# Expert stages with their inner activations in place in PSUM, and the splitting work dealt out anew

**Profiler page.** The page is one execution under the profiler, slowest core; times in us unless marked ns, Lnnn a source line. Parts: engine busy times, 40 slices in busy tenths (PEclk is TensorE's granted clock), DMA queues, the critical chain, the costliest instruction groups (busy, mean ns, idle before and its releaser), DMA issues.

```text
span 772.3 us, 8624 instructions
## 1 busy us (share of the span) xinstructions
PE 654.3 (85%) x2736; PEld 514.4 (67%) x2736; DVE 667.2 (86%) x830; ACT 394.6 (51%) x648; POOL 504.1 (65%) x323
## 2 busy tenths in 40 slices
PE   5778999999996999999626878778776899999996
PEld 3446888788874777777425767667665667777774
DVE  5969999679998879999699999999997768888885
ACT  3424555666663656655366756656511544444441
POOL 0956778999995557775038877677651546666653
PEclk9869999999998699999855555555555699999999
DMA  9800000000005000006052000000000000000000
GB/s 324 245 29 0 1 1 0 1 1 1 0 1 203 16 1 1 0 1 204 15 34 31 20 22 10 22 20 11 21 11 4 0 1 0 1 0 1 1 1 28
DMA packets 33974, 24.86 MB, mean 32 GB/s; under 512 B 18068, under 2 KB 26432, under 8 KB 33412
## 3 DMA queue, kind: packets, MB, share of 16 engines
q1 hardware_dynamic: 33780, 23.53, 11.0%
q10 hardware_dynamic: 144, 0.72, 0.2%
HBM read 22.85 MB, written 1.40 MB: 31 GB/s over the span
## 4 chain that ended last, share of the span: by engine, by line
PE 46%; DVE 36%; issue 13%; ACT 2%; POOL 1%; DMA 1%; DVEq 0%; POOLq 0%
PE ps L1299 12%; PE ps L1301 11%; PE ps L1300 11%; DVE hh L967 6%; DVE sc L1093 4%; DVE att L1110 4%; DVE mx L804 3%; PE ps L1382 3%; DVE own L1085 2%; DVE ctxoT L1097 2%; DVE gated L931 2%; PE ps L1327 2%; DVE accT L940 1%; PE ps L1282 1%; DVE prodn L1075 1%
## 5 line engine op out<-in xcount | busy, mean ns | idle before, releaser
L434 POOL TENSOR_TENSOR hl<-hraw,hh 128x512 fp32r<-128x512 f32 x80 | 116.0, 1451 | 103.4 <-DVE hh L967 103.4
L472 POOL TENSOR_TENSOR pTl<-pT,pTh 128x512 fp32r<-128x512 f32 (+1 forms) x102 | 159.6, 1588 | 25.4 <-ACT pTh L597 16.1
L870 DVE TENSOR_TENSOR xn<-xn,pT 128x512 f32<-128x512 f32 x100 | 132.0, 1320 | 18.1 <-ACT pT L596 12.3
L596 ACT ACTIVATE pT<-ps 128x512 f32<-128x512 f32 (+1 forms) x102 | 61.0, 598 | 74.6 <-PE ps L1382 71.5
L967 DVE CAST hh<-hraw 128x512 fp32r<-128x512 f32 x128 | 91.2, 722 | 4.5 <-ACT hraw L654 4.4
L501 POOL TENSOR_TENSOR steps<-hat,sc 128x1920 f32<-128x1920 f32 x16 | 54.6, 3413 | 42.0 <-DVE sc L1117 41.7
L1299 PE MATMUL ps<-lnTl,wh 128*128 128x512 f32 x192 | 78.8, 410 | 3.2 <-DVE hraw L1266 2.2
L735 ACT ACTIVATE sg<-ps,late 128x512 f32<-128x512 f32 x64 | 43.9, 689 | 72.8 <-PE ps L1301 72.8
L408 POOL TENSOR_TENSOR wl<-w,wh 128x512 fp32r<-128x512 f32 x40 | 57.9, 1458 | 30.7 <-ACT wh L609 30.7
L1301 PE MATMUL ps<-lnTh,wh 128*128 128x512 f32 x192 | 77.4, 403 | 0.0
L1300 PE MATMUL ps<-lnTh,wl 128*128 128x512 f32 x192 | 77.4, 403 | 0.0
(11 more groups left out here) (198 smaller groups left out, 1552.0 us busy)
## 6 DMA issues: line engine op xcount, KB each, us to landing
w<-in_w SPq DMA_DIRECT2D x3, 2048.0 KB, 9.8
ctxT<-in_ctxT SPq DMA_DIRECT2D x3, 1024.0 KB, 9.9
vwin<-window_values SPq DMA_DIRECT2D x16, 192.0 KB, 3.0
late<-in_late SPq DMA_DIRECT2D x1, 1040.5 KB, 12.8
early<-in_early ACTq DMA_DIRECT2D x1, 705.5 KB, 6.1
xres<-in_x SPq DMA_DIRECT2D x1, 512.0 KB, 5.6
window_values<-vst SPq DMA_DIRECT2D x1, 512.0 KB
out_x<-xres SPq DMA_DIRECT2D x2, 256.0 KB, 2.4
```

The source lines that it names most:

```text
L434: pool.tensor_tensor(hl[:, n % 2, c, :], hraw[:, c, :], hh[:, n % 2, c, :].bitcast(F32), ALU.subtract).then_inc(s_hlp, 1)
L472: pool.tensor_tensor(pTl[0:n, j % NPB, :], pT[0:n, j % NPB, :], pTh[0:n, j % NPB, :].bitcast(F32), ALU.subtract).then_inc(s_pl, 1)
L596: act.activation(pT[0:n, j % NPB, :], ps[0:n, j % 3, :], ACT.Exp).then_inc(s_p, 1)
L870: dve.tensor_tensor(dst, dst, pT[0:n, j % NPB, :], ALU.add).then_inc(s_sum, 1)
```

**Starting point.**

| what | value |
| --- | --- |
| time, median of 3 runs | 775.39 us (773.53 to 781.24) |
| span of the profiled execution | 772.3 us |
| expert stage of layer 0 | about 262 to 365 us of the span |
| expert stage of layer 1 | about 615 to 765 us of the span |
| PE busy, window 300 to 320 / 660 to 680 us | 19.52 / 19.00 of 20 us |
| DVE busy, same windows | 19.80 / 16.45 us |
| ACT busy, same windows | 12.18 / 8.35 us |
| POOL busy, same windows | 14.62 / 12.88 us |
| granted TensorE clock in both windows | 1.00 |

**Computes.**

```python
# layer 0 (the reference gathers by expert; the kernel computes all tokens, with a gate of zero where an expert is not taken)
h = _gelu(jnp.einsum('ecd,edf->ecf', xg, w1) + b1[:, None, :])
y = jnp.einsum('ecf,efd->ecd', h, w2) + b2[:, None, :]
wy = y * g[..., None]
...
# layer 1
for e in range(W1.shape[0]):
    h = jax.nn.silu(xt @ W1[e] + b1[e]) * (xt @ W2[e] + b2[e])
    y = y + (h @ W3[e] + b3[e]) * cw[:, e:e + 1]
```

**Patch.** The activations stay in PSUM: gelu writes over the up product, and in layer 1 the multiplication writes over the linear branch, in banks 2 to 5, while the gate branch has banks 0 and 1 of its own and a semaphore of its own. The high half is cast by ScalarE, one chunk later than the activation (in layer 0 VectorE casts chunk 0 of each step); every low half is made by VectorE. GpSimd casts the weights from the down weights of expert 1 on, as well as making their low halves. The loop of ScalarE in layer 1, not shown, is turned in the same way as that of layer 0. The gated product is written over its bank and added from there, so the next user of the bank waits for the sum (`s_acc`) where it waited for the product (`s_comb`).

```diff
...
@@ -293,7 +291,25 @@
         MATS = [[(w1_0, 0), (w2_0, 2)], [(w1_1, 0), (w2_1, 1), (w3_1, 2)]]
 
         UPS, DOWN = slice(0, -1), slice(-1, None)
-        VECTOR_LOWS = [[0, 2], [0]]
+        def sg_bank(k):
+
+            return k % 2
+
+        def hidden_bank(layer, k):
+
+            return k % FC if layer == 0 else 2 + k % 4
+
+        def high_by_vector(layer, k):
+
+            return layer == 0 and k % FC == 0
+
+        def highs_done(layer, k):
+
+            if high_by_vector(layer, k):
+                return s_hhv, k // FC + 1
+            if layer == 0:
+                return s_hha, k - k // FC
+            return s_hha, STEPS * (FC - 1) + k + 1
 
         def raw_bank(h, r):
 
...
@@ -408,6 +416,16 @@
                     pool.tensor_tensor(wl[:, e % 2, at, :], flat(w, e), wh[:, e % 2, at, :].bitcast(F32),
                                        ALU.subtract).then_inc(s_wl, 1)
 
+            def split_weights(layer, e, part):
+
+                if e >= 2 and part == UPS:
+                    pool.wait_ge(s_up, layer * CHUNKS + NH * (e - 1) * FC)
+                if e >= 2 and part == DOWN:
+                    pool.wait_ge(s_dn, layer * STEPS + NH * (e - 1))
+                for w, at in MATS[layer][part]:
+                    pool.tensor_copy(wh[:, e % 2, at, :], flat(w, e)).then_inc(s_wh, 1)
+                low_weights(layer, e, part)
+
             def expert_rows(layer):
 
                 b2 = la("b3_1" if layer else "b2_0")[0:E, :]
@@ -424,17 +442,11 @@
                 low_weights(layer, 0, DOWN)
                 low_weights(layer, 1, UPS)
                 expert_rows(layer)
-                for n in range(STEPS):
-                    e, h = divmod(n, NH)
-                    if h == 1 and e + 1 < E:
-                        low_weights(layer, e + 1, DOWN)
-                    for c in range(FC):
-                        if c not in VECTOR_LOWS[layer]:
-                            pool.wait_ge(s_hh, layer * CHUNKS + n * FC + c + 1)
-                            pool.tensor_tensor(hl[:, n % 2, c, :], hraw[:, c, :], hh[:, n % 2, c, :].bitcast(F32),
-                                               ALU.subtract).then_inc(s_hlp, 1)
-                    if h == 1 and e + 2 < E:
-                        low_weights(layer, e + 2, UPS)
+                for e in range(E):
+                    if e + 1 < E:
+                        split_weights(layer, e + 1, DOWN)
+                    if e + 2 < E:
+                        split_weights(layer, e + 2, UPS)
 
             pool.memset(keyT[:, LEAD - 1:LEAD], 0.0)
             pool.memset(zrow[:], 0.0).then_inc(s_kz, 1)
...
@@ -628,6 +636,17 @@
 
                 act.wait_ge(s_gB, layer * STEPS + n + 1)
                 act.copy(gB[:, n % 2, :], ps[:, GATE_BANK[layer] + n % 2, :]).then_inc(s_gBs, 1)
+
+            def high_hidden(layer, k):
+
+                n, c = divmod(k, FC)
+                if layer == 0:
+                    act.wait_ge(s_act, k + 1)
+                else:
+                    act.wait_ge(s_h, k + 1)
+                if n >= 2:
+                    act.wait_ge(s_dn, layer * STEPS + n - 1)
+                act.copy(hh[:, n % 2, c, :], ps[:, hidden_bank(layer, k), :]).then_inc(s_hha, 1)
 
             def gating(n):
                 act.wait_ge(s_m12, n + 1)
@@ -639,31 +658,27 @@
             act.wait_ge(s_vst, 64)
             first_weights(0)
             gating(0)
-            for n in range(STEPS):
-                e, h = divmod(n, NH)
-                if h == 1 and e + 1 < E:
-                    high_weights(0, e + 1, DOWN)
-                for c in range(FC):
-                    k = n * FC + c
+            for k in range(CHUNKS + 1):
+                if k < CHUNKS:
+                    n, c = divmod(k, FC)
+                    e = n // NH
                     act.wait_ge(s_up, k + 1)
-                    if n >= 1:
-
-                        act.wait_ge(s_hh, k - FC + 1)
-                        act.wait_ge(*lows_done(0, n - 1, c))
                     b, _w = LATE["b1_0"]
-                    act.activation(hraw[:, c, :], ps[:, c, :], ACT.Gelu_apprx_tanh,
+                    act.activation(ps[:, hidden_bank(0, k), :], ps[:, hidden_bank(0, k), :], ACT.Gelu_apprx_tanh,
                                    bias=late[:, b + e * FC + c:b + e * FC + c + 1]).then_inc(s_act, 1)
-                    if n == 1 and c == 2:
-                        spread_gates(0, 0)
-                        first_sum(0, 0)
-                    if n == 1 and c == 3:
-                        first_sum(0, 1)
-                if n == 0:
+                if k >= 1 and not high_by_vector(0, k - 1):
+                    high_hidden(0, k - 1)
+                if k == CHUNKS:
+                    break
+                if n == 1 and c == 2:
+                    spread_gates(0, 0)
+                    first_sum(0, 0)
+                if n == 1 and c == 3:
+                    first_sum(0, 1)
+                if c == FC - 1 and n == 0:
                     gate_rows(0)
-                else:
+                if c == FC - 1 and n >= 1:
                     spread_gates(0, n)
-                if h == 1 and e + 2 < E:
-                    high_weights(0, e + 2, UPS)
 
             layernorm(2)
             turned(2)
...
@@ -926,10 +941,8 @@
 
                 dve.wait_ge(s_dn, layer * STEPS + n + 1)
                 dve.wait_ge(s_gBs, layer * STEPS + n + 1)
-                if n >= 2:
-                    dve.wait_ge(s_acc, layer * STEPS + n - 1)
-                dve.tensor_tensor(gated[:, n % 2, :], ps[:, GATE_BANK[layer] + n % 2, :], gB[:, n % 2, :],
-                                  ALU.mult).then_inc(s_comb, 1)
+                bank = ps[:, GATE_BANK[layer] + n % 2, :]
+                dve.tensor_tensor(bank, bank, gB[:, n % 2, :], ALU.mult).then_inc(s_comb, 1)
 
             def add_up(layer, n):
 
@@ -937,7 +950,7 @@
                 dve.wait_ge(s_comb, layer * STEPS + n + 1)
                 dve.wait_ge(s_b2s, layer * NH + h + 1)
                 acc = accT[:, h * HALF:(h + 1) * HALF]
-                dve.tensor_tensor(acc, acc, gated[:, n % 2, :], ALU.add).then_inc(s_acc, 1)
+                dve.tensor_tensor(acc, ps[:, GATE_BANK[layer] + n % 2, :], acc, ALU.add).then_inc(s_acc, 1)
 
             def add_experts(layer):
 
@@ -961,14 +974,14 @@
 
             def split_hidden(layer, n, c):
 
-                if c == 0 and n >= 2:
-
-                    dve.wait_ge(s_dn, layer * STEPS + n - 1)
-                dve.tensor_copy(hh[:, n % 2, c, :], hraw[:, c, :]).then_inc(s_hh, 1)
-                if c in VECTOR_LOWS[layer]:
-                    dve.wait_ge(s_hh, layer * CHUNKS + n * FC + c + 1)
-                    dve.tensor_tensor(hl[:, n % 2, c, :], hraw[:, c, :], hh[:, n % 2, c, :].bitcast(F32),
-                                      ALU.subtract).then_inc(s_hlv, 1)
+                k = n * FC + c
+                raw = ps[:, hidden_bank(layer, k), :]
+                if high_by_vector(layer, k):
+                    if n >= 2:
+                        dve.wait_ge(s_dn, layer * STEPS + n - 1)
+                    dve.tensor_copy(hh[:, n % 2, c, :], raw).then_inc(s_hhv, 1)
+                dve.wait_ge(*highs_done(layer, k))
+                dve.tensor_tensor(hl[:, n % 2, c, :], raw, hh[:, n % 2, c, :].bitcast(F32), ALU.subtract).then_inc(s_hl, 1)
                 if n == 0 and c == FC - 1:
                     split_gates(layer)
                 if n >= 2 and c == 0:
@@ -1260,10 +1273,9 @@
                     e = n // NH
                     b, _w = LATE["b2_1"]
                     dve.wait_ge(s_act, CHUNKS + k + 1)
-                    if n >= 1:
-
-                        dve.wait_ge(*lows_done(1, n - 1, c))
-                    dve.scalar_tensor_tensor(out=hraw[:, c, :], in0=ps[:, 2 * (k % 3) + 1, :],
+                    dve.wait_ge(s_up, CHUNKS + k + 1)
+                    hidden = ps[:, hidden_bank(1, k), :]
+                    dve.scalar_tensor_tensor(out=hidden, in0=hidden,
                                              scalar=late[:, b + e * FC + c:b + e * FC + c + 1], in1=sg[:, k % 3, :],
                                              op0=ALU.add, op1=ALU.mult).then_inc(s_h, 1)
                 if k >= 1:
@@ -1452,7 +1464,7 @@
                     pe.wait_ge(s_b2s, (layer + 1) * NH)
                 if n >= 2:
 
-                    pe.wait_ge(s_comb, layer * STEPS + n - 1)
+                    pe.wait_ge(s_acc, layer * STEPS + n - 1)
                 dst, hs = ps[:, GATE_BANK[layer] + n % 2, :], slice(h * HALF, (h + 1) * HALF)
                 pe.matmul(dst, expert_row[:, e, :], gTl[:, hs], start=True, stop=False)
                 pe.matmul(dst, expert_row[:, e, :], gTh[:, hs], start=False, stop=True).then_inc(s_gB, 1)
@@ -1464,8 +1476,7 @@
                     weights_ready(layer, e, DOWN)
 
                     pe.wait_ge(s_gBs, layer * STEPS + n + 1)
-                pe.wait_ge(s_hh, layer * CHUNKS + n * FC + c + 1)
```

(47 more changed lines are left out.)

**Outcome.** New time over old: 1.0376, so slower.

| kernel | median us (lowest to highest) | ratio to before, 95% interval |
| --- | --- | --- |
| before | 775.22 (773.53 to 781.24) | |
| changed | 805.59 (804.05 to 807.0) | 1.0376 (1.0343 to 1.0408) |

The change makes the kernel 3.8% slower, about 30 us. The profiled executions differ by 29.9 us (802.2 against 772.3), so the two traces can be set against each other. The ratios under Experiments are to 18 further runs of the kernel before, with a median of 775.74 us.

The account below looks back on a forecast made before the run. VectorE and TensorE together held the first expert stage before; the change unloads VectorE but makes the gate matmul wait for the sum. 775.4 + 18 (layer 0) - 4 (layer 1) - 1 (stage ends) = 788 us, range 778 to 797.

Parts of the forecast that it names:

- the price of layer 0: First expert stage: the gate matmul starts 1.28 us later in each of 14 steps, +18 us.
- the chain of the sum: First expert stage: gate matmul waits for sum, behind chunk 2's gelu, ScalarE's high half and chunk 1's low half; starts 327.45, not 326.17.
- the stage's beginning: Start of the expert stage in layer 0: the forecast sum had no term for a cost there.
- layer 1 gives back 2 to 4 us: Second expert stage: the chain nearly hides, gap about 0.35 us a step against 0.5 before, 2 to 4 us back.
- the two ends: Ends of the expert stages: a shorter VectorE queue gives back about 1 us.
- the other side: Sum in time, both stages at TensorE's rate, gaps of 0.33 and 0.5 us vanish: about 764 us; faster by over 1%: 0.12.

**Why the prediction was wrong.**

The main cause of the measured outcome is the wait of the gate matmul for the sum of step n-2, in place of the product: with the product back in an SBUF tile and everything else of the change kept, the kernel took 772.3 us instead of 805.6, which is 0.9956 of before. The prediction named this cause and the direction (788 us, slower), and gave 778 to 797 us; the time lies above that range. The step that failed is the price of layer 0: its sum had 18 us for the wait, paid at full clock, and nothing for the start of the stage. Measured were 33.8 us: 25.3 from the gate matmul of step 2 to that of step 15, 9.3 at the start, -0.8 at the end.

- That the chain of the sum runs over the gelu of chunk 2, ScalarE's cast and the low half of chunk 1: right. In the trace the gate matmul comes 1.68 us behind the last up matmul; the prediction's sum (327.45 against 325.61) gave 1.84. A step at full clock takes 7.70 us against 6.56 in the steady steps before: 1.14 us more, where 1.28 was forecast.
- That this is paid 14 times at full clock, 18 us: this step failed. TensorE's recurring idle time also lowered its granted clock to 0.82 in six of the 13 steps from gate matmul to gate matmul, which then took 9.30 us: 6 x 1.6 = 9.6 us. With five useless matmuls in the gap, and the wait as long as it was, none of these steps fell and the same 13 took 100.1 us instead of 109.7. The rest, 100.1 - 84.4 = 15.7 us over before, is about what was forecast for full clock. It is a net figure: with the product in SBUF the 13 steps took 82.3 us, so the wait itself costs 17.8 us and the rest of the change gives 2.1 back. The granted clock has two levels, 1.2 and 2.4 GHz, and 0.82 is a mix of both within a step: matmuls of 0.63 us stand in it beside those of 0.39. The Trainium skill, page "TensorE: Matmul & The Clock Gate", section "A second HAM failure mode: psum-queue depth-cycling", tells of a kernel in which frequent short idle times between groups of matmuls make the clock swing between its two levels; by that rule, the trace agrees: idle times of 1.30 us once per step did so, of 0.64 us (the sum moved up) and none at all (product in SBUF) did not.
- That the stage's beginning costs nothing: left out, and it cost 9.3 us. Most of it has another cause than the wait, for with the product in SBUF 8.3 us stay (36.5 us from the split of the tokens to the gate matmul of step 2, against 28.2 before and 37.5 in the changed kernel). The traces divide the 9.3 us: 4.9 lie ahead of the first gate matmul (21.2 us against 16.3), 2.8 between the first and the second, where the granted clock was 0.65 (8.88 us against 6.06 at 1.00), and 1.6 between the second and the third (7.48 against 5.85; 5.87 with the product in SBUF, so this part is mostly the wait). With the product in SBUF the first two parts were 5.3 and 3.0 us. In the first part VectorE's routing operations end 1.4 us later; one of them, of 1.05 us instead of 0.22, stands beside GpSimd's subtraction of a weight block at 259.9 to 261.2 us, which the kernel before did not have there. TensorE idles 3.19 us ahead of the matmuls that count the routed tokens (1.62 before), and fourteen of these take 3.10 us at a granted clock of 0.50 instead of 1.68 at 1.00. And it idles 2.04 us ahead of the first gate matmul, which waits for the split of the gates; VectorE makes that split behind the low half of chunk 3, and so behind ScalarE's late cast. The lower clock from 276 to 283 us follows. This is read from the traces; no run took one of these away by itself, so what each is worth stays open.
- That layer 1 gives back 2 to 4 us, from the gaps alone: 4.1 were measured from the gate matmul of step 2 to that of step 15 (119.2 us against 123.3), by a gap that was forecast as 0.35 us a step and is 0.14, as a step takes 9.17 us and, with the product in SBUF, 9.03. Layer 1 as a whole gives 4.9: its start takes 1.0 us more and its end 1.8 less. With the 0.8 us of layer 0 the two ends give 2.6 us where 1 was forecast. The stretches outside the expert layers, not in the sum, add 1.0 us; 33.8 - 4.9 + 1.0 makes the 29.9 us between the two profiled executions.
- That the other side (all gaps vanish, 764 us) was unlikely: it did not come. Even with the product in SBUF the kernel takes 772.3 us. Its steps in layer 0 are 6.33 us and TensorE is busy for 20.00 of 20 us in each window from 300 to 360 us, so the gaps there do vanish; but they were smaller than the 0.33 us taken (6.56 - 6.33 = 0.23 us a step, and 2.1 us in the 13 steps together), and the 764 us lacked the 8.3 us that the stage's start then still costs.

The wait is enough by itself: put alone into the kernel before, it gave 808.9 us, with 8.8 us of the loss in layer 0 and 26.2 in layer 1, where the changed kernel nearly hides it (1.8 us).

One thing that the change did bring: VectorE's low halves took 0.69 us each in layer 0, where before, with both inputs in SBUF, they took 0.69 or 1.65 to 1.67 us. All 16 that ran beside an operation of GpSimd were of the long kind and all 16 that did not of the short one (mean 1178 ns at 300 to 360 us, against 692 ns in the changed kernel). The Trainium skill, page "SBUF — State Buffer", section "Who interferes with whom", says that a VectorE instruction with at most one SBUF input, outside the modes in which it uses both of its port pairs, does not contend with GpSimd, and that one with two SBUF inputs contends with a GpSimd instruction that reads SBUF; by that rule, the trace agrees. It is not that GpSimd had less to do: the 11 low halves of the changed kernel's layer 0 that ran beside GpSimd's casts and subtractions, with one input in PSUM, took 0.69 us too. It bought little time: with the gate's wait undone, TensorE sets the pace in layer 0, and the whole rest of the change is worth 0.4%.

**What to carry to other kernels.**

When a tile is dropped and a result left in the buffer it came from, ask what the next writer of that buffer now waits for, and where that instruction stands in its engine's order; here a buffer of 2 x 512 columns let the gate matmul of every regular step of layer 0 start 1.4 us sooner behind the last up matmul (0.32 against 1.68 us). If the tile must go, move the last reader up: the addition placed directly behind the multiplication took back 22 of the 30 us. And price idle time of TensorE at more than its length where it recurs: here 17.8 us of waiting came with 9.6 us of lower clock.

**What the hardware showed that was not expected.**

With an idle time of 1.30 us ahead of each gate matmul, every second step from the third on ran in part at the lower clock, in a regular pattern of one step of 7.70 and one of 9.30 us. With 0.64 us in a step of 7.03 us no such step did, and with the wait alone put into the kernel before, 0.97 us in a step of 7.37 us left the clock at 1.00 in layer 0. With the 1.30 us filled by five matmuls that compute nothing the clock stayed at 1.00, and the kernel became 10.6 us faster.

A VectorE subtraction of 128x512 float32 with both inputs in SBUF took 0.69 us alone and 1.66 us beside GpSimd, with nothing between; with one input in PSUM it took 0.69 us in both cases.
